# Second-norm shifts on GpSimd, border columns on ScalarE, and a reordered GpSimd program in a three-layer graph attention kernel

## The diff under test

GpSimd makes the second norm's shift right after its rstd, and takes the additions of b2 for half B between the powers of half A (in the third layer later still). X is only z * g2; the missing beta2 is added to the residual twice, once for the aggregate, whose weights add up to one, and once for itself (`residual`, with beta2 doubled in place by VectorE). VectorE makes the scores of the near half in one operation (`near_scores`), and those of the far half one tile at a time; ScalarE makes the far half's columns. In the opening, VectorE's masks in half B go from tiles 2, 4, 7 to 3, 6, and the row scaling and two splits go behind the first sums.

```diff
-        DVE_MASKS = [... (2, 4, 7) if l == 0 else (3,))[half] ...]
+        DVE_MASKS = [... (3, 6) if l == 0 else (3,))[half] ...]
 # GpSimd
+            def second_power(u, r):
+                t = u % HALVES * UR + r
+                power(1, t, t + 1, u * UR + r + 1)
+                pool.wait_ge(rstd_ready[1], u * UR + r + 1)
+                pool.tensor_scalar(shift[:, 1, t:t + 1], mv[:, 1, t, 0:1], rstd[:, 1, t:t + 1], -1.0, ALU.mult, ALU.mult)\
+                    .then_inc(shift_ready[1], 1)
             def affine(u, r):
-                step(pool.tensor_tensor(X[:, t, 0:D], h[:, t], row_s[:, l, 2], ALU.mult))
-                pool.tensor_tensor(X[:, t, 0:D], X[:, t, 0:D], row_s[:, l, 3] if l < L - 1 else x_in[:, t], ALU.add)\
-                    .then_inc(x_ready, 1)
+                ins = pool.tensor_tensor(X[:, t, 0:D], h[:, t], row_s[:, l, 2], ALU.mult)
+                if l < L - 1:
+                    ins.then_inc(x_ready, 1)
+                else:
+                    step(ins)
+                    pool.tensor_tensor(X[:, t, 0:D], X[:, t, 0:D], x_in[:, t], ALU.add).then_inc(x_ready, 1)
+            def residual(u, r):
+                pool.wait_ge(x_ready, u * UR + r + 1)
+                if u == r == 0:
+                    pool.wait_ge(betas_doubled, 1)
+                pool.tensor_tensor(h[:, t], X[:, t, 0:D], row_s[:, l, 3], ALU.add).then_inc(residual_ready, 1)
 # after the masks of B
+                if l:
+                    residual(A - 1, 0)
+                    residual(A - 1, 1)
                 for r in range(UR):
                     power(0, r, r + 1, A * UR + r + 1)
+                if l:
+                    residual(A - 1, 2)
+                    residual(A - 1, 3)
...
                 for r in range(UR):
                     add_b2(A, r)
-                for r in range(UR):
-                    add_b2(B, r)
-                for half in range(HALVES):
-                    ...      # powers and affines of A, then those of B with the masks of the next layer
+                if l < L - 1:
+                    for r in range(UR):
+                        second_power(A, r)
+                        add_b2(B, r)
+                    for r in range(UR):
+                        affine(A, r)
+                        residual(A, r)
+                    for do, r in (...the order of before, with second_power for power...):
+                        do(B + 1 if do is mask else B, r)
+                else:
+                    second_power(A, 0)
+                    for r in range(1, UR):
+                        second_power(A, r)
+                        affine(A, r - 1)
+                    affine(A, UR - 1)
+                    front_power(2, 0)
+                    add_b2(B, 0)
+                    ...      # front powers, with add_b2(B, 1), (B, 2) and (B, 3) between them
 # VectorE
-            def second_shift(u, r):
-                ...          # s_ij[:, t], then the shift
+            def near_scores(l):
+                n = (HALVES * l + 1) * UR
+                dve.wait_ge(dots_done, n)
+                dve.wait_ge(rstd_ready[1], n)
+                dve.tensor_tensor(s_ij[:, 0:UR], s_mid[:, 0:UR], rstd[:, 1, 0:UR].unsqueeze(2).to_broadcast([P, UR, 2]), ALU.mult)\
+                    .then_inc(s_ready, UR)
+            def far_scores(l, r):
+                ...          # as in second_shift, s_ij[:, t] alone
 # VectorE, opening: splits and row scaling
                 for t in range(NT):
                     scores(B, t)
-                    if l == 0 and t in (4, 6):
-                        split_low(next(chunks))
...
+                first_sums(B, (0, 1))
                 if l == 0:
-                    split_low(next(chunks))
-                    split_low(next(chunks))
-                first_sums(B, (0, 1))
+                    score_rows(1)
+                    for _ in range(4):
+                        split_low(next(chunks))
 # VectorE, second sums of A
                 for r in range(UR):
                     second_sum(A, r)
-                    if r:
-                        second_shift(A, r - 1)
                     second_stats(A, r)
...
-                second_shift(A, UR - 1)
                 if l + 1 < L:
+                    near_scores(l)
                     columns(l + 1, 0)
-                if l + 1 == L:
-                    front_stats(0, 0)
-                    front_stats(0, 1)
                 for k in range(KH):
                     hidden_low(B, k)
                     if l + 1 == L:
-                        ...  # front_first and front_stats in k = 0 to 5
+                        ...  # front_stats from k = 0, front_first from k = 2, to k = 6
 # VectorE, second sums of B
-                        second_shift(B, r - 1)
+                        far_scores(l, r - 1)
...
                 if l + 1 < L:
-                    second_shift(B, UR - 1)
-                    columns(l + 1, 1)
+                    far_scores(l, UR - 1)
 # ScalarE
+            def far_columns(l):
+                act.wait_ge(s_ready, (l + 1) * NT)
+                act.activation(s8[:, UR:NT], s_ij[:, UR:NT, 1], ACT.Copy, scale=1.0 - SLOPE)
+                act.activation(s2[:, UR:NT], s_ij[:, UR:NT, 1], ACT.Copy, scale=SLOPE)
+                act.activation(c8[:, UR:NT], s_ij[:, UR:NT, 0], ACT.Identity, scale=1.0 - SLOPE, bias=attn_bias8[:, l:l + 1])\
+                    .then_inc(cols_ready, 1)
                     for r in range(UR):
+                        if r == UR - 1:
+                            far_columns(l + 1)
                         second_norm(B, r)
-                        if r < UR - 1:
+                        if r < UR - 2:
                             exps(HALVES * (l + 1), r)
+                    exps(HALVES * (l + 1), UR - 2)
```

More of the change, by code:

```diff
@@ L86, in adj_ffn_kernel @@
         attn_bias = sb("attn_bias", [P, L])
+        attn_bias8 = sb("attn_bias8", [P, L])
         k_dot = sb("k_dot", [P, L, 2])
@@ L183, in adj_ffn_kernel @@
         s_copied = sem("s_copied")
+        dots_done = sem("dots_done")
         cols_ready = sem("cols_ready")
@@ L218, in adj_ffn_kernel @@
         x_ready = sem("x_ready")
+        betas_doubled = sem("betas_doubled")
+        residual_ready = sem("residual_ready")
         n1_ready = sem("n1_ready")
@@ L239, in splits @@
                     (4 * CHUNKS, STAGES * CHUNKS))[l]
-        DVE_MASKS = [((0,) if l == 0 else (), (2, 4, 7) if l == 0 else (3,))[half] for l in range(L) for half in range(HALVES)]
+        DVE_MASKS = [((0,) if l == 0 else (), (3, 6) if l == 0 else (3,))[half] for l in range(L) for half in range(HALVES)]
         def masks_before(u, t, by_dve):
@@ L321, in power, with front_power @@
                     .then_inc(rstd_ready[kind], 1)
+            def second_power(u, r):
[4 more added lines that the diff above has]
+                    .then_inc(shift_ready[1], 1)
+            def front_power(kind, r):
+                power(kind, r, r + 1, r + 1)
             def own_edge(it):
@@ L352, in affine @@
                 pool.wait_ge(z_ready, u * UR + r + 1)
-                step(pool.tensor_tensor(X[:, t, 0:D], h[:, t], row_s[:, l, 2], ALU.mult))
-                pool.tensor_tensor(X[:, t, 0:D], X[:, t, 0:D], row_s[:, l, 3] if l < L - 1 else x_in[:, t], ALU.add)\
-                    .then_inc(x_ready, 1)
+                ins = pool.tensor_tensor(X[:, t, 0:D], h[:, t], row_s[:, l, 2], ALU.mult)
[5 more added lines that the diff above has]
+            def residual(u, r):
+                l, half = divmod(u, HALVES)
+                t = half * UR + r
+                pool.wait_ge(x_ready, u * UR + r + 1)
+                if u == r == 0:
+                    pool.wait_ge(betas_doubled, 1)
+                pool.tensor_tensor(h[:, t], X[:, t, 0:D], row_s[:, l, 3], ALU.add).then_inc(residual_ready, 1)
             pool.memset(neg_half[:], -0.5).then_inc(norm_consts, 1)
@@ new lines, in _ @@
+                if l < L - 1:
[5 more added lines that the diff above has]
+                        residual(A, r)
+                    for do, r in ((second_power, 0), (mask, 0), (second_power, 1), (affine, 0), (second_power, 2), (mask, 1),
+                                  (second_power, 3), (mask, 2), (affine, 1), (affine, 2), (mask, 3)):
+                        do(B + 1 if do is mask else B, r)
[7 more added lines that the diff above has]
+                    add_b2(B, 0)
+                    front_power(2, 1)
+                    front_power(3, 0)
+                    add_b2(B, 1)
+                    front_power(2, 2)
+                    front_power(3, 1)
+                    add_b2(B, 2)
+                    front_power(2, 3)
+                    front_power(3, 2)
+                    add_b2(B, 3)
+                    front_power(3, 3)
@@ L420, in _ @@
                     affine(GNN - 1, r)
+                elif kind == 1:
+                    second_power(GNN - 1, r)
                 else:
```

(38 more changed lines are left out.)

## The program it belongs to

```python
def gnn(x, adj, ...):                     # x: (8, 1024, 256)
    mask = adj + eye(N) > 0
    for l in range(3):
        si, sj = x @ attn_w[l, :D], x @ attn_w[l, D:]
        s = si[:, :, None] + sj[:, None, :] + attn_b[l]
        s = where(mask, where(s >= 0, s, 0.2 * s), -inf)
        agg = softmax(s, -1) @ x
        h = layernorm(x + agg, g1[l], beta1[l])                      # first norm
        ff = gelu(h @ W1[l] + b1[l]) @ W2[l] + b2[l]
        x = layernorm(h + ff, g2[l], beta2[l])                       # second norm
    return x
x = x + gnn(layernorm0(x), adj, ...)      # layernorm0: no gain, no bias
n = layernorm(layernorm0(x)) * ln_g + ln_b
a = n @ attn_w.T + attn_b + layernorm0(x)
y = gelu(a @ fc1_w[e].T + fc1_b[e]) @ fc2_w[e].T + fc2_b[e]   # two experts e per core, 512 rows each
out = x + gelu(y @ next_w.T + next_b)
```

## Where the time went without the edit

| | |
|---|---|
| median of 3 runs | 363.64 us (363.27 to 364.2) |
| the profiled execution | 365.36 us, span of its slowest core 363.6 us |
| spans of the cores | 358.2 to 363.6 us |
| TensorE matmul busy | 317.1 us (87% of the span) |
| VectorE busy | 279.5 us (77%) |
| ScalarE busy | 219.8 us (60%) |
| GpSimd busy | 193.8 us (53%) |
| chain that ended last | DVE 36%, PE 25%, POOL 25%, issue 7%, ACT 4%, DMA 1% |
| mean granted TensorE clock | 0.938 to 0.973 of full speed, by core |

### Its profile

One profiled execution on the slowest core, in us unless ns is written; L12 is line 12 of the kernel. 1 busy time (PEld: TensorE's weight loads), 2 busy tenths in 40 slices (PEclk: granted clock), 3 DMA queues, 4 the chain that ended last, 5 costly groups with the idle time before them and its releaser, 6 DMA issues.

```text
span 363.6 us, 5317 instructions; the slowest of 8 cores (358.2 to 363.6 us)
## 1 busy us (share of the span) xinstructions
PE 317.1 (87%) x1778; PEld 218.5 (60%) x1778; DVE 279.5 (77%) x764; ACT 219.8 (60%) x354; POOL 193.8 (53%) x297
## 2 busy tenths in 40 slices
PE   2449878899799679989999877998998999999996
PEld 0437747368368457846747766783673674454485
DVE  3999998677879998868789998976937857916521
ACT  2988277693482267789267227777907645745732
POOL 1417453498325679569832666959989455400000
PEclk9989999999899899999889969999988999999899
DMA  6999611300110000015012000200520000000101
GB/s 193 263 262 214 222 59 61 115 0 2 58 60 0 0 0 3 0 59 163 13 59 60 0 0 10 108 0 0 163 70 2 1 3 1 0 2 0 58 2 58
DMA packets 11437, 21.28 MB, mean 59 GB/s; under 512 B 1425, under 2 KB 8081, under 8 KB 11282
## 3 DMA queue, kind: packets, MB, share of 16 engines
q1 hardware_dynamic: 11120, 20.88, 19.6%
q10 hardware_dynamic: 290, 0.07, 0.1%
HBM read 19.89 MB, written 1.05 MB: 58 GB/s over the span
## 4 chain that ended last, share of the span: by engine, by line
DVE 36%; PE 25%; POOL 25%; issue 7%; ACT 4%; DMA 1%; DVEq 0%; POOLq 0%; ACTq 0%
DVE prob L529 7%; DVE junk L445 7%; POOL h L345 6%; POOL h L346 6%; POOL rstd L320 5%; PE agg L1249 5%; PE ff L1319 4%; PE work L1249 4%; DVE h L559 3%; PE ff L1273 3%; PE agg L1209 2%; POOL var_e L319 2%; DVE s_ij L625 2%; DVE stats L563 2%; PE work L1299 2%
## 5 line engine op out<-in xcount | busy, mean ns | idle before, releaser
L1209 PE MATMUL agg<-X,prob 128*128 128x257 f32 x288 | 71.5, 401 | 6.2 <-ACT prob L945 5.4
L1273 PE MATMUL ff<-w2s,prob 128*128 128x256 f16 x576 | 67.6, 279 | 0.6 <-DVE prob L581 0.6
L1209 PEld LDWEIGHTS agg<-X,prob 128*128 128x128 f32 x288 | 56.1, 201 | 17.0 <-ACT prob L945 8.8
L336 POOL TENSOR_TENSOR prob<-prob,nbr_t 128x512 f32<-128x512 f32 x42 | 51.9, 1254 | 22.4 <-DVE prob L529 21.6
L1273 PEld LDWEIGHTS ff<-w2s,prob 128*128 128x128 f16 x576 | 57.3, 100 | 9.8 <-DVE prob L581 1.5
L1249 PE MATMUL work<-inT,w1s 128*128 128x512 f16 x192 | 49.4, 400 | 7.6 <-DVE prob L581 5.2
L897 ACT ACTIVATE h<-h,shift,rstd 128x256 f32<-128x256 f32 x48 | 27.8, 596 | 42.7 <-DVE shift L458 42.3
L945 ACT ACTIVATE prob<-prob,s 128x512 f32<-128x512 f32 x48 | 34.1, 718 | 29.5 <-POOL prob L336 29.0
L1249 PE MATMUL agg<-inT,w1s 128*128 128x512 f16 x192 | 46.9, 397 | 0.4 <-DVE prob L581 0.4
L319 POOL TENSOR_TENSOR var_e<-mv,eps_row 128x1 f32<-128x1 f32 (+1 forms) x66 | 15.0, 227 | 59.5 <-DVE mv L566 21.4
L320 POOL TENSOR_TENSOR rstd<-var_e,neg_half 128x1 f32<-128x1 f32 (+1 forms) x66 | 38.2, 579 | 5.2
(11 more groups left out here) (139 smaller groups left out, 567.4 us busy)
## 6 DMA issues: line engine op xcount, KB each, us to landing
chunk<-in_w SPq DMA_DIRECT2D x20, 512.0 KB, 4.6
prob<-in_adj SPq DMA_DIRECT2D x8, 512.0 KB, 13.5
row_s<-in_rows SPq DMA_DIRECT2D x1, 1536.0 KB, 26.3
h<-in_x SPq DMA_DIRECT2D x2, 512.0 KB, 5.9
nbr<-in_x SPq DMA_DIRECT2D x2, 512.0 KB, 3.7
attn_row<-in_attn_rows SPq DMA_DIRECT2D x1, 512.0 KB, 27.2
out<-nbr_t SPq DMA_DIRECT2D x2, 256.0 KB, 2.1
out<-nbr_t SPq DMA_DIRECT2D x4, 128.0 KB, 1.9
```

Of the source, the lines that this page charges most:

```text
L336: pool.tensor_tensor(prob[:, 1 - half, t], prob[:, 1 - half, t], nbr_t[:, t, half * U:(half + 1) * U], ALU.subtract)\
L1209: ins = pe.matmul(sum_bank[half][r][:, 0:D + 1], prob[:, 1 - half, t, r * P:(r + 1) * P], X[:, t, :], start=(t == 0 or bool(near) and t == ...
L1273: ins = pe.matmul(ff[r % 2][:, 0:D], hid[:, k, i, r * P:(r + 1) * P], w2s[:, slot, j, k], start=(k == 0 and i + j == 0), stop=(k == KH - 1 ...
```

## Forecast, written ahead of the run

No single engine was taken as the bound: TensorE, 87% busy, waits for a chain alternating between VectorE and GpSimd. Terms -1.0 - 5.0 - 2.4 + 1.4 = -7.0 us took 363.6 to 356.6 us, range 352.0 to 361.5 us.

## Measured

Run time went down by 1.4%.

The kernel after the change takes 359.06 us (median of 4 runs) against 363.61 us before: a ratio of 0.9864, with a 95% interval of 0.9838 to 0.9890. Timed again later beside other kernels on another chip the ratio was 0.9811 (0.9783 to 0.9840). Runs in which a die was held at a lower clock are left out of every ratio; in the last comparison they were many, so I give ratios there and no medians.

What follows compares the result with a forecast made beforehand.

Steps and rivals of the forecast that it cites:

- opening: First layer's opening: moved scaling and splits mostly come back later, one mask leaves VectorE for GpSimd; gain 1.0 us.
- second sums of half A, three layers: VectorE's rstd waits go with powers ahead of additions, shifts leave VectorE; gains 2.5, 0.8, 1.7, together 5.0 us.
- the stages between, with the two layer borders: Two layer boundaries: border columns on ScalarE, X ready one GpSimd addition earlier; gain 1.2 us each, together 2.4 us.
- GpSimd's extra shifts and the last norms: GpSimd gets a shift and self-wait for each of 24 tiles, also on the last norms' path; loss 1.4 us.
- The danger that I had named: Moved splits and scaling delay first layer's first product, GpSimd becomes each layer's new wait: 366 us; chance of slower 0.05.

## Review

### Why the prediction was right in sign and range, and wrong in its parts

Two measures are used: the time, which is that of the slowest core, and the lead of an operation, by which it starts earlier than in the kernel before, at the median of the eight cores' traces.

**The whole.** 356.6 us was predicted, a gain of 7.0 us; measured were 359.06 us (4.55 us less than before, 0.9864) and, on a second chip, 0.9811. The range of 352.0 to 361.5 us held both. That is luck in good part, as all four terms of the sum were wrong, in opposite directions:

| | put at, us | lead gained, us |
|---|---|---|
| opening | 1.0 | 3.6 |
| second sums of half A, three layers | 5.0 | 0.5 + 1.3 + 1.4 |
| the stages between, with the two layer borders | 2.4 | 0.1 |
| GpSimd's extra shifts and the last norms | -1.4 | 0.0, and -0.8 against an undisturbed end of before |

**The main cause** is in two halves of equal size. VectorE's opening, with a mask less and with weight splits and row scaling moved to where it stood idle, gives by itself a ratio of 0.9906; the rest of the change without it gives 0.9907, above all by taking the second norm's shifts and per-tile scores off VectorE and, in the third layer, by making the powers ahead of the additions of b2.

**The opening was put at 1.0 us and gave 3.6 us** (3.56 us of lead at the first product; 0.12 us with the opening put back). I had said that the moved splits and scaling mostly come back later and that one mask leaves VectorE. Two things were missing. The moved work filled the 0.80 and 0.62 us that VectorE spent idle on rstd just ahead of that product. And a mask or a split is not a fixed price: the masks took 1.53, 1.09 and 0.69 us before and 0.89 and 0.69 us after, and one of the splits ahead of the product 1.80 us before, where all four take 1.2 us each after. The stretch from half A's last score to the first product shows the sizes, as it is the same on all eight cores to 0.03 us: 29.30 us before and 25.22 us with the new opening alone. Of these 4.08 us about 1.2 us are the third mask (0.69 us and 0.47 us of wait for its own score), 1.4 us the idle time, 1.0 us the shorter masks and 0.6 us the shorter split, 4.2 us in all. The kernel after takes 25.82 us, as the doubling of beta2 (0.68 us on VectorE) stands in it too. Neither part does it alone: the mask alone gave 1.0 us in this stretch (28.30 us) and 0.9988 in time, and the moved splits with the old masks 1.4 us (28.23 us against 29.63 us with the opening as before in the same kernel) and nothing in time, since TensorE's clock then fell in the first hidden layer on seven of eight cores. The danger that I had named, that the moved work would delay this product, did not come true.

**The second sums of half A were put at 5.0 us, by GpSimd's powers going ahead of its additions of b2 and by the shifts leaving VectorE.** From half A's first second sum to half B's first hidden tile the kernel before took 13.50, 14.32 and 14.49 us in the three layers and the kernel after 12.99, 13.00 and 10.35 us. I had put 2.5 us in the first layer, where 0.5 us came, and 0.8 us in the second, where 1.3 us came. The third gave most of its 4.1 us back: over the stretch up to the first expert it kept 1.4 us (43.04 to 41.67 us by median starts, 42.6 to 41.3 us on the fastest cores), against the 1.7 us that I had put.

In the first two layers the order, the first of the two reasons, was wrong even in sign. With the additions put back ahead of the powers and the shifts left on GpSimd the two stretches fell further, to 11.52 and 11.61 us, and the kernel took 0.9718 of the kernel before. With the new opening alone the first stretch was 13.50 us as before. So it was the rest of the second-norm part that shortened them, by 2.0 and 2.7 us: by VectorE's timelines above all the shifts and per-tile scores that left VectorE's program, though these were not undone one by one. The new order costs 1.5 and 1.4 us of that, as VectorE's reductions beside the additions take 0.85 us for 0.39 and the last rstd comes later (a wait of 0.89 us for 0.55). I had read the chain through GpSimd's sixteen additions as time to be won in full, when VectorE's own wait at its end was a mere 0.53 us in the first layer:

```profile
87.00 0.22 DVE L625 SCALAR_TENSOR_TENSOR s_ij<-s_mid,rstd,zero_row 128x2 f32<-128x2 f32 x1 [0.53 <-POOL rstd L320]
```

The Trainium skill (GPSIMD Engine Reference, Key points) says that GpSimd shares its SBUF interfaces with VectorE and contends with VectorE instructions that have two SBUF inputs. By that rule, the trace agrees: the reduction of `h` and `attn_row` goes from 0.39 to 0.85 us and the two-input `s_mid` from 0.22 to 0.56 us, while the second sum, which reads one input from PSUM, stays at 0.41 to 0.42 us and the one-input statistics at 0.43 us throughout.

**In the third layer the order did count**, for an engine that I had not named. With the additions put back there VectorE no longer waited for rstd, as it had for 4.71 us before, but ScalarE waited 7.72 us for the first shift (7.55 us before), the hidden tiles stood behind it, and the stretch took 12.47 us against 10.35 us. So 2.0 us of the 4.1 us came without the order and 2.1 us with it. The additions, moved among the front powers, then held back a front norm (1.46 us) and TensorE (2.39 us). With the additions put back the kernel took 0.9825 of the kernel before, which its time can't tell from the kernel after.

**The layer borders were put at 2.4 us and gave it only where the clock held.** From the last second sum of half B to the next layer's first score that needs the broadcast the kernel before took 10.5 to 10.6 us on all cores (one 11.83 us at the second border). The kernel after took 9.12 us at 2.4 GHz, a gain of 1.4 us; 10.2 to 10.5 us on the cores granted 0.79 or 0.81 of the clock over the stretch, a gain of 0.1 to 0.4 us; and 11.5 to 11.8 us on those granted 0.57 to 0.65, a loss of about 1 us. At the first border one core of eight held its clock and at the second three; medians are 10.98 and 10.45 us. ScalarE's columns did shorten VectorE's path to the guard by 1.3 us (5.31 us from the last score to the guard on core 4 before, 4.01 us on core 2 after). But TensorE runs sixteen sums ahead of the broadcast in its program, and these took 3.71 us at the full clock and 5.33 us where it fell, on two cores of the kernel after:

```profile
205.38 3.71 PE L1262 MATMUL agg<-X,prob 128*128 128x257 f32 x16
```

```profile
202.97 5.33 PE L1262 MATMUL agg<-X,prob 128*128 128x257 f32 x16
```

**The loss through GpSimd's extra shifts and at the last norms was put at 1.4 us and is 0.8 us from the first expert on.** The leads hide it: 6.82 us at the first expert, 6.88 us at the last hidden tile. But the profile of before was slow in just this part (granted clock 0.81 for 4 to 14 us on six cores). Its two cores at the full clock took 54.4 us from the first expert to the end, as did all eight cores of two other kernels with the same code there; six cores of the kernel after took 55.1 to 55.3 us and two 55.7 and 55.8 us.

**The slowest core.** The traces' median core gained 6.8 us, the timed median 4.55 us. The timed runs bear both out: on average their median core took 359.9 us before and 353.2 us after, and their slowest core lay 2.4 us above it before, 3.7 us in the three runs of the kernel after that gave the 0.9864, and 2.5 us in its five runs on the second chip. In the profiled execution core 5 took 357.2 us and core 2 352.7 us. The excess arose in three stages in which core 5's clock fell and core 2's did not: 1.1 us in the first hidden layer, 2.4 us at the second border and 1.0 us from there to the first expert. The prediction had no term for this.

### What to carry to other kernels

Before moving work of one engine in front of or between another's, ask what each pair of neighbours costs side by side: an addition on GpSimd made VectorE's two-input reduction 0.85 us long instead of 0.39 us, and the move that was to remove waits of 0.53 and 1.33 us cost 1.5 and 1.4 us. A chain's share is no price; read the idle time at its end, and take the wait away from the engine that has other work (here by giving its shift away) before reordering what makes it wait. Two moves can be lost in the noise alone and be worth 0.9% together, so undo them one by one before either is called useless. And look at the granted clock of the profile that all others are compared with: here a slow end of it hid a loss of 0.8 us.

### What the runs showed of the hardware

A VectorE mask with two SBUF inputs took from 0.69 to 1.54 us, a product with two SBUF inputs on GpSimd from 0.69 to 0.97 us. These operations of VectorE were long only when an instruction of GpSimd was running as they began: in the kernel after, on its eight cores, all 32 of the two-input `s_mid` that began so took 0.56 us and all 96 others 0.22 us; the reductions of `h` and `attn_row` took 0.4 to 1.2 us when they began so, and 0.4 us in each of the 179 other cases, though in 103 of these GpSimd began an instruction meanwhile.

The granted TensorE clock fell to 1.2 GHz after waits of 1.57 to 2.6 us in one core and not in its neighbour with the same program and the same waits: at the second border all of them had waited 2.59 us for the last score, and three had 1.00 of the clock in the stretch, four 0.81 and one 0.62. A border took 9.12 us, 10.45 us and 11.49 us at these three. Longer waits went with more falls. Just ahead of the first product TensorE waited 0.97 us with the new opening alone, and the clock then held on all eight cores, as it did on five cores of the kernel before that waited 1.41 to 1.43 us; with the doubling of beta2 it waited 1.57 to 1.59 us and the clock fell on 11 of 32 cores, in the four profiles of kernels with both; with the old masks it waited 1.15 and 1.98 us and the clock fell on seven of eight. Such a fall cost 1.1 us in the first hidden layer. The Trainium skill (TensorE: Matmul & The Clock Gate, Part 1) describes a gate set by how busy the array has been recently, and adds that where it switches varies from run to run; the cores of the second border agree with that.
